# First attention: the fourth projection and its take go ahead of a score and its maxima

### What does this kernel compute?

```python
q = (x @ Wq).reshape(B, T, HQ, DH).transpose(0, 2, 1, 3)
kv = (x @ Wkv).reshape(B, T, 2, HK, DH)
k = kv[:, :, 0].transpose(0, 2, 1, 3)
v = kv[:, :, 1].transpose(0, 2, 1, 3)
q = q * cos + _rotate_half(q) * sin          # k likewise
scores = where(causal, -inf, einsum(q, k) * DH ** -0.5)
out = softmax(scores) @ v
x = _layernorm(x + out @ Wo)
```

### Which lines change?

In each group TensorE's fourth slot (the projection of the next group's fourth tile, or in the last group a part of the output product) goes ahead of the score of the fourth head's tiles 1 and 0. In VectorE's order the take of the fourth projection goes ahead of the maxima of that score. Nothing is added or removed.

```diff
@@ tensor
                     beside(2)
                     score(i, 2, 0)
                     turn(i, 1, 1)
+                    beside(3)
                     score(i, 3, 2)
-                    beside(3)
                     score(i, 3, 1)
                     turn(i, 1, 2)
                     turn(i, 2, 0)
@@ vector
                         take_qk(i + 1, 2)
                     turn_rinv(i, 0)
                     maxima(i, 2, 0)
-                    maxima(i, 3, 2)
                     if i < LAST:
                         take_qk(i + 1, 3)
+                    maxima(i, 3, 2)
                     take_turned(i, 1)
                     maxima(i, 3, 1)
```

### What does the profiler show before the change?

One profiled execution on the slowest core, in us unless ns is written; L12 is line 12 of the kernel. 1 busy time (PEld: TensorE's weight loads), 2 busy tenths in 40 slices (PEclk: granted clock), 3 DMA queues, 4 the chain that ended last, 5 costly groups with the idle time before them and its releaser, 6 DMA issues.

```text
span 341.4 us, 6827 instructions; the slowest of 8 cores (337.3 to 341.4 us)
## 1 busy us (share of the span) xinstructions
PE 326.4 (96%) x2189; PEld 265.5 (78%) x2189; DVE 235.6 (69%) x745; ACT 209.1 (61%) x547; POOL 166.6 (49%) x160
## 2 busy tenths in 40 slices
PE   8969999999999999999999999999999999989993
PEld 3749778796877869779687878887998867749992
DVE  2578888898888897888853125754176878634974
ACT  3266978889888897878874402573435888812430
POOL 0634147259577686837310331069855994401431
PEclk9989999999999999999999999998999999999987
DMA  7359511223102011110111100402153222000000
GB/s 181 111 164 273 182 43 37 76 60 81 59 24 62 21 34 62 31 58 18 39 58 33 33 0 0 156 0 101 40 187 121 61 67 61 2 2 0 4 0 31
DMA packets 10707, 21.96 MB, mean 64 GB/s; under 512 B 3632, under 2 KB 4272, under 8 KB 10288
## 3 DMA queue, kind: packets, MB, share of 16 engines
q1 hardware_dynamic: 10672, 21.53, 20.9%
HBM read 21.00 MB, written 0.52 MB: 63 GB/s over the span
## 4 chain that ended last, share of the span: by engine, by line
PE 76%; DVE 8%; POOL 7%; issue 6%; ACT 2%; POOLq 0%; DVEq 0%; ACTq 0%
PE bank L405 11%; PE bank L374 9%; PE bank L419 8%; PE bank L390 7%; PE bank L339 7%; PE bank L1003 6%; PE bank L1589 5%; POOL a_qk L765 3%; PE bank L362 3%; PE bank L1283 3%; PE bank L1270 3%; PE bank L136 2%; PE bank L1031 2%; PE bank L1305 2%; PE bank L1602 1%
## 5 line engine op out<-in xcount | busy, mean ns | idle before, releaser
L536 ACT ACTIVATE a_probs<-bank,a_nmax 128x256 f32<-128x256 f32 (+3 forms) x128 | 66.6, 531 | 13.3 <-DVE a_nmax L632 11.1
L632 DVE CUSTOM_DVE_ANT_0 bank<-bank,mask_rows 128x256 f32<-128x256 f32 (+3 forms) x128 | 60.6, 507 | 9.3 <-PE bank L374 8.9
L374 PE MATMUL bank<-a_k_t,a_q_t 128*128 128x256 f32 (+2 forms) x256 | 62.1, 351 | 2.4 <-ACT a_probs L536 1.2
L765 POOL TENSOR_TENSOR a_qk<-a_q_cos,a_q_sin 128x320 f32<-128x320 f32 x32 | 28.0, 876 | 48.1 <-DVE a_q_sin L624 48.1
L544 ACT COPY a_probs_t<-bank 128x512 f32<-128x512 f32 x64 | 36.6, 588 | 22.7 <-PE bank L390 21.5
L390 PE MATMUL bank<-ident,a_probs 128*128 128x128 f32 x320 | 47.5, 276 | 0.0
L374 PEld LDWEIGHTS bank<-a_k_t,a_q_t 128*128 128x128 f32 x256 | 38.6, 192 | 7.1 <-issue 4.9
L390 PEld LDWEIGHTS bank<-ident,a_probs 128*128 128x128 f32 x320 | 38.7, 142 | 4.8 <-ACT a_probs L536 1.2
L339 PE MATMUL bank<-a_w_qkv,x_t 128*128 128x384 f32 x192 | 40.0, 347 | 0.9 <-issue 0.9
L405 PE MATMUL bank<-a_probs_t,a_v 128*64 128x512 f32 (+3 forms) x256 | 38.0, 439 | 0.1
L339 PEld LDWEIGHTS bank<-a_w_qkv,x_t 128*128 128x128 f32 x192 | 32.8, 190 | 2.1 <-issue 1.1
(11 more groups left out here) (173 smaller groups left out, 632.0 us busy)
## 6 DMA issues: line engine op xcount, KB each, us to landing
a_spread<-a_by_row SPq DMA_DIRECT2D x16, 256.0 KB
a_w_raw<-in_w_qkv SPq DMA_DIRECT2D x8, 384.0 KB, 6.3
w_raw<-in_w_experts SPq DMA_DIRECT2D x5, 512.0 KB, 3.6
a_ug_raw<-in_w_ug SPq DMA_DIRECT2D x8, 256.0 KB, 8.6
a_w_out<-in_w_o SPq DMA_DIRECT2D x1, 2048.0 KB, 14.5
raw_room<-in_w_experts SPq DMA_DIRECT2D x4, 512.0 KB, 4.6
down<-in_w_dp SPq DMA_DIRECT2D x1, 1024.0 KB, 7.9
raw_room<-in_w_qk SPq DMA_DIRECT2D x1, 1024.0 KB, 6.0
```

What stands on the lines that cost most here:

```text
L374: mm = pe.matmul(s_bank[c][:, col:col + wide], q_t[:, h, t * P:(t + 1) * P], k_t[m][:, 0:wide], start=(m == 0 and (t, col) == tiles[0]), s ...
L536: e = act.activation(probs[:, h % 2, PROB_AT[t]:PROB_AT[t] + w], s_bank[c][:, col:col + w], ACT.Exp, bias=nmax[:, h % 2, t:t + 1], scale=- ...
L632: m = dve.tensor_tensor_reduce(at, at, mask_rows[:, T - (t + 1) * P:], -1.0, -MASKED, ALU.add, ALU.min, nmax[:, h % 2, t:t + 1])
L765: pool.tensor_tensor(qk[:, t, 0:QK, :].rearrange("p h d -> p (h d)"), q_cos[:, t % 2, :], q_sin[:, t % 2, :], ALU.add)
```

### How fast was the old version?

| what | value |
|---|---|
| time, median of 3 runs | 343.17 us (342.65 lowest) |
| the profiled execution's own time | 343.26 us |
| its span | 341.4 us on the slowest core |
| granted TensorE clock, mean of a core | 0.978 to 0.998 of full speed |
| TensorE busy | 326.4 us, 96% of the span |
| VectorE busy | 235.6 us, 69% |
| ScalarE busy | 209.1 us, 61% |
| GpSimd busy | 166.6 us, 49% |
| L632, the maxima | 128 pieces, 507 ns each on average |
| one pair of maxima (tiles 1 and 0), 116.26 to 117.02 us | 0.76 us |
| fourth take's first instruction in that group | starts at 117.04 us |

### What happened to the run time?

The edit cost 2.2% of the run time.

The changed kernel is slower: 349.96 us median of 4 runs (349.26 to 350.69) against 342.96 us for the kernel before, a ratio of 1.0225 with a 95% interval of 1.0203 to 1.0246. Taken on 343.17 us that is 7.7 us; the two medians lie 7.0 us apart. The 342.96 us counts one execution of 381.95 us in a slow state, which the ratio leaves out. The profiled execution took 349.87 us, its span is 348.1 us (341.4 before).

The account below looks back on a forecast made before the run. The prediction took TensorE to bound this stretch. Seven groups of 0.7 us are 4.9 us, the eighth perhaps 0 to 0.4 us; from 343.2 us it forecast 348.0 us, range 344.3 to 350.3.

Parts of the forecast that it names:

- The fourth projection can't start earlier: TensorE, fourth projection: VectorE's copy of the values empties its bank at 115.63 us; its weights already start loading at 115.68.
- The empty slot on TensorE is no cost of its own: TensorE ahead of the fourth projection: about 0.5 us late, alone 0.1 to 0.3 us per group, included in the exponential's delay.
- the exponential is 1.1 us late: VectorE to ScalarE: take ends at 118.12, maxima take some 0.75 us, exponential starts about 118.9 instead of 117.75.
- ScalarE's idle 0.34 us before it rounds the keys absorbs a third of this: ScalarE before rounding the keys: idle time absorbs a third of the 1.1 us, leaving its chain 0.7 to 0.8 us late.
- The first turn of the fourth head gets the delay in full: TensorE, fourth head's first turn: already waits for its exponentials, so gets ScalarE's 0.7 to 0.8 us delay in full.
- The eighth group costs 0 to 0.4 us: Last group, which has no projection: its change of order costs perhaps 0 to 0.4 us.
- The way to a faster kernel: Projection ends earlier, take and GpSimd's sums 0.3 us sooner, exponentials not in the way: seven 0.3 us waits go, 341 us.

### Why was the prediction wrong in size?

The measured cause: with VectorE's take of the fourth projection (it reads the projection out of its bank) ahead of the row maxima of a score, the fourth head's first exponential on ScalarE, which needs these maxima, comes 1.1 us late in each group. ScalarE does two copies of turned probabilities only behind that exponential, and TensorE may turn (transpose) the next group's queries and keys only when the first of these copies has emptied the bank. These turns then start 3.38 us behind the take instead of 2.24 us, groups take 21.88 us instead of 20.75, and seven of them explain 7 x 1.13 = 7.9 us of the 8.1 us by which the first attention ends later. VectorE's exchange alone gave 350.02 us (ratio 1.0247, 1.0229 to 1.0265), both together 349.96 us (1.0225, 1.0203 to 1.0246), and in their traces the first attention ends within 0.2 us of each other.

- *The fourth projection can't start earlier, because its one bank must be read first.* Right. It waits 0.51 us in an empty slot in each group, until VectorE's copy of the values ends. The Trainium skill (Perfetto Trace Analysis, Optimization Strategy) says that the same gap repeating on the engine that should be busy can mean too little on-chip memory for the next tile. The trace agrees: the gap is there in every group, and it is the wait for the single bank `misc`, while the kernel has given the other seven their own uses.
- *The empty slot on TensorE is no cost of its own beside the late exponential.* Right. With VectorE's exchange alone the slot is filled, and the groups take 21.89 us, with the slot empty 21.88 us.
- *The take ends some 1.1 us behind its start, the maxima cost 0.75 us more, and the exponential is 1.1 us late.* Right to a tenth: forecast 118.9 us on the scale of before, measured 118.88.
- *ScalarE's idle 0.34 us before it rounds the keys absorbs a third of this, so 0.7 us a group remain.* This step failed, and it is the term that was mis-sized: 1.13 us was measured for 0.7. The idle time is still there after the change, 0.32 us. ScalarE stands idle because it waits for TensorE's turns, and these turns wait for ScalarE's own copy. A delay that goes round such a ring moves the idle time along with it and takes nothing from it. The wait was in the code of `turn_qk` (the third head's copy out of that bank). The profile before put TensorE's wait ahead of these turns down to GpSimd's sums, but the copy came at the same time: from the start of the exponential to the turns it was 1.53 us before and 1.54 us after, so this path had nothing to spare. Where TensorE's exchange alone delayed the sums, 1.96 us passed there and the copy was in time. I had only followed the waits that the rows named.
- *The first turn of the fourth head gets the delay in full.* The step missed: its wait did not change (0.17 us by its weight load before and after), since TensorE had already been stopped one step earlier. With ScalarE's two copies put ahead of the exponential, that turn waits 0.50 us, ScalarE's idle time before the rounding is used up, a group loses 0.77 us, and the kernel takes 347.88 us. That this is near my sum of 348 us is in part luck: there the exponential is late because it stands behind the copies, no longer because of the maxima, and the kernel before took 341.85 us beside it, so the loss is 6.0 us and not 4.8.
- *The eighth group costs 0 to 0.4 us.* Not tried apart. From the last turns of queries and keys (8.14 us late) to the last part of the output product (8.11 us late) nothing more is lost.
- *The way to a faster kernel, a projection that ends earlier, take and sums 0.3 us sooner.* It did not happen: the take starts 1.35 us behind the projection's first weight load, as it did before (1.36 us). It could not have paid as counted either: with sums 0.3 us sooner the turns would still have waited for ScalarE's copy, which came when the sums did.

The direction was right and the size was about 0.6 of the measured one (4.8 us for 7.7). The median lies just under the upper end of 350.3 us, while the ratio taken on 343.17 us gives 350.9, above it. Slower by over 2% had been given 0.13 and is what came.

### What carries over to other kernels?

Idle time absorbs a delay only if what ends it is independent of the delayed engine. Before counting it, ask who ends the wait and what that one waits for in turn; if the answer is the delayed engine, the delay goes through in full. A row names one releaser of a wait, and another may have come at the same time: list each semaphore that the next step on the bottleneck needs and when it came. Here two paths met at the same turns, and so a delay of about 1.1 us on either cost all of it. And an instruction put ahead of another in an engine that runs in order delays all that stands behind it, here two copies that had no need of the exponential.

### What was not expected?

- Either half of the change alone costs about as much as both: 350.02 us with VectorE's exchange, 349.29 us with TensorE's, 349.96 us with the two. In the first the turns of queries and keys wait for ScalarE's copy, in the second for GpSimd's sums, since TensorE's exchange makes the take 1.08 us late. In the kernel before both had come at the same time.
- TensorE's empty slot of 0.51 us in a group is worth nothing while a later wait is longer. In the changed kernel the slot is there and no turn of the third head waits; with VectorE's exchange alone the slot is filled and such a turn waits 0.3 us. The groups take 21.88 and 21.89 us.
